# A transformer pair of blocks: the loop over batches written out, with the stages of two batches taking turns

### What does this kernel compute?

```python
x = L0_attn_x                                   # [8, 512, 128]
h = _layernorm(x) * (1 + ca) + sa               # modulated per batch
x = x + ga * _L0_attn_ref(h)                    # first attention: q = k = v = h
h = _layernorm(x) * (1 + cb) + sb
x = x + gb * _L0_ffn_ref(h, ...)                # experts: top 8 of 32, in 4 of 8 groups, and a shared one
...
h = _layernorm(x) * (1 + ca) + sa
x = x + ga * _L1_attn_ref(h, WQ, bQ, ...)       # second attention, with relative bias
h = _layernorm(x) * (1 + cb) + sb
x = x + gb * _L1_ffn_ref(h, ...)                # six local layers, not touched here
```

### Which lines change?

The hardware loop becomes straight code for 8 batches, with constant targets of the counters. The stages run in the order experts of batch b, first attention of b + 1, second attention of b. Each boundary is cut into steps that are put between the units of a stage of the other batch: the experts' end and the second attention's start beside the next batch's first attention; the first attention's end, the norm and the router beside the second attention; the second attention's end beside the next experts. A stage's first products are issued ahead of the last values of the stage before. The copies of the 384-wide transposes go from VectorE to ScalarE, so that each has two tiles of four. The norms' square root leaves ScalarE for an add and a power on GpSimd. X, GATE and the first attention's HT get buffers of their own, the gates are loaded per batch, and the bank for the value products is now one (P[7]).

```diff
-    X = sb("X", [128, TT, D])
+    X = [sb(f"X{i}", [128, TT, D]) for i in range(2)]
+    HT0 = sb("HT0", [128, SEQ])
...
-            if u >= LC and unit(u - LC)[1] == TT - 1:
+            if u >= LC and unit(u - LC)[1] >= TT // 2:
                 copy_probabilities(act, lambda out, x: act.activation(out, x, ACT.Copy), a, b, u - LC)
...
# TensorE: steps put beside another stage
+        def beside_first(p, u):
+            if u == 0:
+                turn_result(p)
+            elif u == 11:
+                turn(p, "a1_", XN, P[7])
+            elif u == 13:
+                project(p, 0)
+            elif u == 15:
+                project(p, 1)
+
+        def beside_second(n, u):
+            if u == 0:
+                outputs(n, "a0_", 0, P[7])
+            elif u == 2:
+                outputs(n, "a0_", 1, P[7])
+            elif u == 13:
+                turn(n, "m_", XN, P[7])
+            elif u == 15:
+                logits(n)
+
+        def beside_experts(p, n, e):
+            if p >= 0 and e == 1:
+                outputs(p, "a1_", 0, P[0])
+            elif p >= 0 and e == 3:
+                outputs(p, "a1_", 1, P[0])
+            elif p >= 0 and e == 5:
+                turn_heads(p)
+            elif p >= 0 and e == 7:
+                project_out(p)
+            elif n < nbatch and e == 10:
+                if p >= 0:
+                    wait(pe, "a1_bo", p, 1)
+                turn(n, "a0_", XN0, P[0])
...
-        head(0, "a0_", 0)
-        with pe.Fori(0, nbatch) as it:
-            attention(it, "a0_", 0)
-            experts(it)
-            head(it, "a1_", 1)
-            attention(it, "a1_", 1)
-            head(it + 1, "a0_", 0)
+        turn(0, "a0_", XN0, P[0])
+        attention(0, 0, None, False, None, nothing)
+        for u in range(UN):
+            beside_second(0, u)
+        begin_experts(0)
+        for b in range(nbatch):
+            n = b + 1
+            if n < nbatch:
+                experts(b, lambda: two_scores(n, 0, 0, ("m_sg", b, EP + 1)))
+                attention(n, 0, b, True, None, lambda: two_scores(b, 1, 0, ("a0_mx", n, UN - 2)))
+                attention(b, 1, n, True, ("a0_mx", n, UN), lambda: begin_experts(n))
+            else:
+                experts(b, nothing)
+                for u in range(UN):
+                    beside_first(b, u)
+                attention(b, 1, None, False, None, nothing)
...
# VectorE: the same for its steps, the router one step at each unit
+        def beside_second(n, u):
+            if u in (1, 3):
+                divided(n, "a0_", u // 2, P[7])
+            elif u == 4:
+                wait(ve, "a0_on", n, 2)
+                ve.wait_ge(s_gl, 32 * (n + 1))
+                gated(n, "a0_g", ON[:], 0)
...
+            elif u in (11, 12):
+                normal(n, "m_", X[n % 2], ((0, 1), (2, 3))[u - 11])
+            elif 18 <= u < 48:
+                route(n, u - 18)
...
# GpSimd
+        def deviation(b, a, sd=SD, mv=MV, rd=RD):
+            wait(pool, a + "mv", b, TT)
+            pool.tensor_scalar(sd[:], mv[:, :, 1], EPS, None, ALU.add).then_inc(done(a + "sd"), 1)
+            wait(pool, a + "sd", b, 1)
+            pool.tensor_tensor(rd[:], sd[:], MHALF[:], ALU.pow).then_inc(done(a + "rd"), 1)
```

More of the change, by code:

```diff
@@ L71, in blocks @@
     MODT = sb("MODT", [128, 2, 6, NB])
-    GATE = sb("GATE", [128, ROWS - 1, NB, D])
+    GATE = [sb(f"GATE{i}", [128, ROWS - 1, D]) for i in range(2)]
     BIAS1 = sb("BIAS1", [128, GH, SEQ])
@@ L143, in blocks @@
     CB = sb("CB", [128, TT, 3, E], BF16)
[L145 to L149, removed]
+    SG = [PT[4][:, i, :] for i in range(2)]
+    HU = [PT[4][:, 2 + i, :] for i in range(2)]
+    HI = [PT[5][:, i, :] for i in range(2)]
+    YT = PT[5][:, 2, :]
+    CBT = PT[5][0:96, 3, 0:SEQ // 2].bitcast(BF16)
     P = [psum[:, i, :] for i in range(8)]
@@ L174, in add @@
     def add(prefix, items):
-        more = 512 if prefix == "a1_" else 0
         for name, per in items:
-            c[prefix + name] = Count(sem(prefix + name), per, per + more)
+            c[prefix + name] = Count(sem(prefix + name), per)
     UN = GH * TT
@@ L235, in blocks, with gate @@
     xwork = x_work.rearrange("b (t p) d -> b p t d", p=128)
[L237 to L243, removed]
+    def gate(r, b):
+        return GATE[b % 2][:, r, :].unsqueeze(1).broadcast_to([128, TT, D])
     def sync_program(sp):
@@ L311, in tensor_program, with turn @@
             pe.matmul(P[6 + h % 2], FLIP, PT[h // HPG][:, h % HPG, :], start=True, stop=True).then_inc(s_bt, 1)
-        def turn(it, a, xn):
-            wait(pe, a + "xn", it, TT)
+        def turn(b, a, xn, at):
+            wait(pe, a + "xn", b, TT)
             for t in range(TT):
-                last = pe.transpose(P[0][:, 128 * t:128 * t + 128], xn[:, t, :], ident)
+                last = pe.transpose(at[:, 128 * t:128 * t + 128], xn[:, t, :], ident)
             last.then_inc(done(a + "xt"), 1)
[L320 to L326, removed]
-            for t in range(TT):
[L328 to L382, removed]
@@ new lines, in two_scores @@
+        def two_scores(b, which, u, free=None):
+            a, key = ("a1_", KF) if which else ("a0_", HT0)
+            h, qt = unit(u)
+            n = 128 * (qt + 1)
+            if qt == 0:
+                wait(pe, a + "qm", b, h // 2 + 1)
+                if h == 0 and which:
+                    wait(pe, a + "qkc", b, 2)
+            if u >= NS:
+                wait(pe, a + "mx", b, u + 2 - NS)
+            elif free:
+                wait(pe, *free)
+            for side in range(2):
+                rows = slice(64 * side, 64 * side + 64)
+                last = pe.matmul(SC[(u + side) % NS][:, 0:n], QM[h // 2 % 2][rows, 128 * qt:128 * qt + 128], key[rows, 0:n],
+                                 start=True, stop=True)
+            last.then_inc(done(a + "sc"), 2)
@@ new lines, in transposes, with values @@
+        def transposes(b, a, u):
+            qt = unit(u)[1]
+            wait(pe, a + "ex", b, u + 1)
+            if u >= 3:
+                copied(pe, a, b, u - 3)
+            for kt in range(qt + 1):
+                last = pe.transpose(TP[u % 3][:, 128 * kt:128 * kt + 128], PR[u % NS][:, 128 * kt:128 * kt + 128], ident)
+            last.then_inc(done(a + "pt"), 1)
+        def values(b, a, g, kt):
+            if kt == 0:
+                copied(pe, a, b, (g + 1) * HPG * TT - 5)
+                copied(pe, a, b, (g + 1) * HPG * TT - 1)
+                if g:
+                    wait(pe, a + "og", b, g)
+                else:
+                    wait(pe, a + "vp", b, TT)
+            for j in range(HPG):
+                h = HPG * g + j
+                last = pe.matmul(P[7][32 * j:32 * j + 32, 128 * kt:SEQ], VP[:, kt, PADD * h:PADD * h + PADD],
+                                 PT[h % NPT][:, kt, 128 * kt:SEQ], start=(kt == 0), stop=(kt == TT - 1))
+            if kt == TT - 1:
+                last.then_inc(done(a + "pv"), 1)
@@ new lines, in vals, with outputs @@
+        def vals(b, which, t):
+            a, x = ("a1_", HT) if which else ("a0_", HT0)
+            if t:
+                wait(pe, a + "vp", b, t)
+            pe.matmul(P[7], x[:, 128 * t:128 * t + 128], WV[which][:], start=True, stop=True).then_inc(done(a + "v"), 1)
+        def outputs(b, a, k, at):
+            if k == 0:
+                wait(pe, a + "og", b, NG)
+            else:
+                wait(pe, a + "on", b, 1)
+            for t in range(2):
+                for g in range(NG):
+                    last = pe.matmul(at[:, SELW * t:SELW * t + SELW], OG[:, g, 256 * k + 128 * t:256 * k + 128 * t + 128],
+                                     SEL[:, g, :], start=(g == 0), stop=(g == NG - 1))
+            last.then_inc(done(a + "o"), 1)
@@ new lines, in logits, with turn_heads, project_out @@
+        def logits(b):
+            wait(pe, "m_ht", b, 1)
+            for t in range(TT):
+                last = pe.matmul(P[7][:, E * t:E * t + E], HT[:, 128 * t:128 * t + 128], GW[:], start=True, stop=True)
+            last.then_inc(done("m_lg"), 1)
+        def turn_heads(b):
+            wait(pe, "a1_on", b, 2)
+            for t in range(TT):
+                last = pe.transpose(P[0][:, 128 * t:128 * t + 128], ON[:, t, :], ident)
+            last.then_inc(done("a1_nt"), 1)
+        def project_out(b):
+            wait(pe, "a1_ntc", b, 1)
+            for t in range(TT):
+                last = pe.matmul(P[0][:, 128 * t:128 * t + 128], OT[:, 128 * t:128 * t + 128], WOT[:], start=True, stop=True)
+            last.then_inc(done("a1_wo"), 1)
@@ new lines, in beside_experts, with attention @@
+        def beside_experts(p, n, e):
[11 more added lines that the diff above has]
+                turn(n, "a0_", XN0, P[0])
+        def attention(b, which, other, begun, free, follow):
+            a = "a1_" if which else "a0_"
@@ L384, in attention @@
             for u in range(UN + LT):
-                if u < UN and u % 2 == 0:
-                    two_scores(u)
```

(356 more changed lines are left out.)

431 lines of the change are left out of this document (159 added, 272 removed).

### Where does the old version spend its time?

The page is one execution under the profiler, slowest core; times in us unless marked ns, Lnnn a source line. Parts: engine busy times, 40 slices in busy tenths (PEclk is TensorE's granted clock), DMA queues, the critical chain, the costliest instruction groups (busy, mean ns, idle before and its releaser), DMA issues. The chain is left out here.

```text
span 5525.5 us, 180956 instructions
## 1 busy us (share of the span) xinstructions
PE 4958.8 (90%) x73215; PEld 3067.8 (56%) x73410; DVE 4190.1 (76%) x8123; ACT 3239.5 (59%) x4468; POOL 1905.3 (34%) x1114
## 2 busy tenths in 40 slices
PE   5888888887888869999999999999999999999996
PEld 2344443444444336666666666666666666666664
DVE  4565665666566558888888888888888888888886
ACT  2354453644445346666666666666666666666664
POOL 0000000000000025555545554555445455555453
PEclk9899898988999889999999999999999999999998
DMA  2000000000000012122221221222121211222113
GB/s 100 3 7 1 7 6 3 6 3 7 3 5 6 3 49 71 45 48 48 69 48 45 48 67 44 48 48 69 44 48 48 66 46 47 48 69 48 45 47 86
DMA packets 222879, 213.62 MB, mean 39 GB/s; under 512 B 78027, under 2 KB 190942, under 8 KB 220494
## 3 DMA queue, kind: packets, MB, share of 16 engines
q1 hardware_dynamic: 222030, 201.62, 14.4%
HBM read 67.20 MB, written 18.94 MB: 16 GB/s over the span
## 5 line engine op out<-in xcount | busy, mean ns | idle before, releaser
L1615 POOL TENSOR_TENSOR l_ROT<-l_ROT,l_T 128x1024 f32<-128x1024 f32 x392 | 920.4, 2364 | 1332.7 <-DVE l_T L1438 1332.7
L1621 POOL TENSOR_TENSOR l_ROT<-l_ROT,l_RN 128x1024 f32<-128x1024 f32 x390 | 734.1, 1904 | 298.5 <-ACT l_RN L1353 289.4
L503 ACT ACTIVATE b_PR<-b_SPO,b_NB 128x128 f32<-128x128 f32 (+3 forms) x1024 | 555.1, 560 | 290.9 <-DVE b_NB L625 266.8
L625 DVE CUSTOM_DVE_ANT_0 b_SPO<-banks,b_BIAS 128x128 f32<-128x128 f32 (+3 forms) x1024 | 489.1, 486 | 226.1 <-PE banks L354 137.1
L1304 ACT ACT_TABLE_LOAD x437 | 560.7, 1283 | 12.4 <-issue 4.6
L1429 DVE TENSOR_TENSOR l_ROT<-banks,l_ROPE 128x1024 f32<-128x1024 f32 x392 | 470.3, 1200 | 127.1 <-ACT l_SQ L1314 127.1
L1438 DVE TENSOR_TENSOR l_T<-banks,l_ROPE 128x512 f32<-128x512 f32 x784 | 500.5, 680 | 0.0
L365 PE MATMUL banks<-w_ident,b_PR 128*128 128x128 f32 x2560 | 447.0, 291 | 37.1 <-ACT b_PR L503 37.1
L365 PEld LDWEIGHTS banks<-w_ident,b_PR 128*128 128x128 f32 x2560 | 274.0, 141 | 363.5 <-DVE b_PT L225 116.8
L1444 DVE TENSOR_REDUCE l_SS<-l_SQ 128x16 f32<-128x1024 f32 x392 | 473.7, 1209 | 0.0
L808 POOL TENSOR_SCALAR b_QM<-b_QF,b_HM 128x512 f32<-128x512 f32 x64 | 44.4, 696 | 1188.6 <-ACT b_QF L495 860.2
(11 more groups left out here) (195 smaller groups left out, 9691.4 us busy)
## 6 DMA issues: line engine op xcount, KB each, us to landing
l_VB<-l_VA SPq DMA_DIRECT2D x784, 128.0 KB, 2.3
l_XA<-scratch_x_work SPq DMA_DIRECT2D x51, 256.0 KB, 3.0
l_XR<-scratch_x_work SPq DMA_DIRECT2D x49, 256.0 KB, 3.5
scratch_x_work<-l_XO SPq DMA_DIRECT2D x48, 256.0 KB, 2.3
l_WQKV<-in_Wqkv SPq DMA_DIRECT2D x7, 1536.0 KB
l_XL<-l_XRES SPq DMA_DIRECT2D x193, 32.0 KB
l_XL<-l_XRES SPq DMA_DIRECT2D x193, 31.8 KB
b_PT<-scratch_ebrow SPq DMA_DIRECT2D x4, 1024.0 KB, 9.4
```

The source lines that it names most:

```text
L503: act.activation(PR[u % NS][:, 0:n], SP_[u % NS][:, 0:n], ACT.Exp, bias=NBI[u % NS][:], scale=-1.0)\
L625: ve.tensor_tensor_reduce(out=SP_[u % NS][:, 0:n], in0=SC[u % NS][:, 0:n], in1=bias, scale=-1.0, scalar=3e38, op0=ALU.add, op1=ALU.min, ac ...
L1615: pool.tensor_tensor(x, x, T2[:, i, :], ALU.add).then_inc(done("ad"), 1)
L1621: pool.tensor_tensor(x, x, RN[:, LH * i:LH * i + LH].unsqueeze(2).broadcast_to([128, LH, LD]), ALU.mult).then_inc(done("nr"), 1)
```

### How fast was the old version?

| | us |
|---|---|
| median of 3 runs | 5519.35 (5516.76 to 5522.21) |
| profiled execution, own time | 5527.29 |
| its span in the trace | 5525.5 |

### What was predicted before the run?

TensorE was taken to bound the packed stages, cutting the period from 238.9 to about 198 to 200 us. Seven batch changes at 41 us plus 10 give 297 us less: 5222 us, range 5155 to 5285.

### Did it help?

The edit saved 4.2% of the run time.

| | before | after |
|---|---|---|
| median, us | 5520.78 (5516.76 to 5523.04) | 5288.84 (5287.22 to 5290.84) |
| span of the profiled execution, us | 5525.5 | 5287.3 |

The ratio is 0.958 (95% interval 0.9565 to 0.9595): 232 us less. 297 were forecast, to 5222.

The account below looks back on a forecast made before the run.

Parts of the forecast that it names:

- TensorE's work as the floor: Per 238.9 us batch, TensorE bounds attentions and experts; the boundaries' 70 us shrink to 33.7, so at best 36 go.
- The clock: First two boundaries, granted 0.74 and 0.66, run at full clock when packed; first attention's 0.95 gives another 2 us.
- Room on VectorE and ScalarE: Second attention: VectorE near 55 of some 68 us after 8 us of copies leave, ScalarE about 50; both fit.
- The turn of the loop: Between batches, outside the boundaries: first scores issued early give perhaps 3 us more per batch.
- The price of the inserted steps: Steps that wait in an in-order queue hold up the softmax behind them; 1 us per batch taken back.
- the forecast's slow rival: 90-odd steps stall VectorE over half a microsecond each, or straight-code gaps eat 41 us: about 5560 us; slower chance 0.04.
- The edges and the sum: First and last batch: some 10 us from dropping a needless ninth-batch head; 7 x 41 + 10 = 297 us.

### Why was the prediction right in direction and too large in size?

**The main cause.** The kernel took 232 us less, where 297 were forecast. It got faster because the chains between the stages (norms, router, divisions), which left TensorE idle, now run while TensorE works on the other batch. Per period of one batch its idle time fell from 36.4 to 13.6 us, and its busy time for as many products from 202.5 to 191.0. Writing out the loop alone, without any interleaving, saved 34.4 us in the blocks, of 238; putting just the boundary with the router back between its two stages lost 111 of the other 204. How the remaining 93 divide among the other two boundaries, the early first products, the second buffers and the gates' new place was not measured. The change also took the norms' square root off ScalarE, whose table loads of 1.28 us fell from 7 to 2 per period; but this did not make a bare norm shorter: with the boundary put back TensorE waited 6.27 us for it, and 5.7 before the change.

**TensorE's work as the floor: right.** The forecast took the boundaries' products at full clock and the stages' busy time as what must remain, 58.07 + 58.61 + 42.98 + 33.7 = 193.4, less 2 for the clock, so about 191 us per batch. Measured were 191.0, and 189.0 once more waits were gone.

**The clock: right.** In the kernel before, two boundaries were granted 0.74 and 0.66 of full speed, and the forecast took their work to run at full clock when packed. The mean over a period rose from 0.91 to 0.99. With the router's boundary put back, TensorE waited for 6.27 and 10.03 us and the granted clock of that stretch was 0.71: 1.00 up to the first wait, 0.50 behind it and through the second, and 1.00 again once TensorE was back at work without a break. The Trainium skill (TensorE: Matmul & The Clock Gate, part 1) names two states of the gate, half rate and full, 1.2 and 2.4 GHz; the means between, by that rule, mix the two, and the trace agrees in that both ends are seen, 0.50 and 1.00.

**Room on VectorE and ScalarE: right.** Forecast were some 55 and 50 us busy in the second attention with the boundary's steps beside it, of 68; measured 50.6 and 46.4, of 74.7 (1117.3 to 1192 us after). VectorE had even more room than the change made for it: with the copies of the 384-wide tiles back on VectorE the blocks ended at 1759.5 us, against 1760.2.

**The turn of the loop: near, in part by chance.** The forecast gave it perhaps 3 us per batch. The loop written out alone saved 4.3 per batch; TensorE's 4.9 us of waiting for issue went, but 4.10 us of waiting for ScalarE came in their place, and of the 6 us by which the batch read in its trace was shorter, 3.2 are busy time, at a clock of 0.93 beside 0.91.

**The price of the inserted steps: the term that failed.** The forecast charged 1 us per batch for steps that wait in an in-order queue, and let stand the 5.3 us that TensorE idled within the two attentions before, so some 6 us in all. Idle time was 13.6, so by the same reckoning the price was some 8 us. The steps that cost were few: four of TensorE's products that stood one unit (one of an attention's 64 rounds of scores and softmax) behind the engine that makes their operand waited 1.50, 1.43, 1.36 and 1.53 us, 5.8 of each period, as TensorE runs some three units ahead of ScalarE's exponentials.

With these steps and ScalarE's beside them moved by one or two units, so that two or three lie between, and the router begun two units later, the four waits vanished, the period fell from 204.6 to 197.05 us, its idle time to 8.0, and the kernel took 5226.62 us, beside a forecast of 198 to 200 and 5222. That the whole time comes so near is in part chance: 10 of the 62 us were saved in the local layers, which the move does not touch, and the 10 forecast for the edges never came.

The router's 30 small steps, which the forecast feared too, cost next to nothing: TensorE was busy for 44.33 of 45 us beside them. Nor did straight code bring gaps, as the forecast's slow rival had it; that rival's figure also did not follow, since 41 us per period eaten up leave some 5510 us and not 5560. The Trainium skill (PSUM — Partial Sum Buffer, Engine vs sequencer instructions) states that VectorE's and ScalarE's queues are strictly in order and that products start in program order; the trace agrees, as scores that were free to go started only behind the projection that had waited 1.50 us, and that projection waited for a ScalarE step that stood behind an exponential.

**The edges and the sum: also too large.** The forecast added 10 us at the first and last batch. The blocks gained 238.35 us in the trace, and 7 x 34.3 = 240 of that are the periods, so the edges gave nothing, even -2; where their 10 us went was not taken apart. The sum also counted 41 us per batch where the text before it had said some 40, so the 1 us charged for the steps never entered it. Together: 7 x (41 - 34.3) = 47 us from the periods and 12 from the edges make 59 of the missing 65; the rest is the difference between the profiled executions (238) and the medians (232).

### What carries over to other kernels?

When stages of two batches are interleaved, count the idle time of the bounding engine that the boundaries hold, and its work there at full clock: that difference is what can be had. Then place each step by how far the bounding engine runs ahead of the others: a step whose operand crosses from another engine cost about 1.4 us here at one unit behind it, and nothing at two (one step) or three (three steps), while the router's steps, which stay on an engine with room, cost next to nothing.

### What was not expected of the hardware?

The part behind the blocks, the same in all kernels, took 3527.0 and 3527.1 us before and after, but 3516.8, 3517.5, 3529.7 and 3513.1 in the four experiments' traces (steps further apart, copies back on VectorE, straight code alone, router's boundary put back). The cause was not looked for. Differences below 20 us between these kernels are therefore read from the end of the part that was changed, not from the whole time.
